# An attention and retrieval feed-forward kernel: all engines' instruction lists reordered in the first and in the last feed-forward step

### What does this kernel compute?

```python
h = h + _L0_ffn_ref(_layernorm(h), W_up, W_down, W_q, keys, down_embed, up_embed)

def _L0_ffn_ref(x, ...):
    q = einsum('btd,ed->bte', x, W_q).reshape(b, t, 2, 4, 64).transpose(2, 0, 1, 3, 4)
    sim = einsum('pbthn,hkpn->pbthk', q, keys)
    scores_xy, idx_xy = top_k(sim, 8)                 # per half
    all_scores = sx[..., :, None] + sy[..., None, :]  # 64 pairs per head
    scores, pk = top_k(all_scores, 8)
    indices = take_along_axis(all_idx, pk)            # of 1024 experts
    w = silu(einsum('btd,bthkd->bthk', x, down_embed[indices]) * softmax(scores))
    experts = einsum('bthk,bthkd->btd', w, up_embed[indices])
    dense = silu(x @ W_up.T) @ W_down.T
    return dense + experts
```

### What was edited?

In step 0 tile 2's residual sum, statistics and norm go ahead of tile 1's exponentials on VectorE, GpSimd and ScalarE, and on TensorE tile 2's transposes, its key scores and half of tile 1's dense up-projection go ahead of the counts that they followed. In `drain` the second count goes ahead of the wait for tile 10's sums, `w_copies` goes behind the silus, and the products are dealt out otherwise. One reordering also acts in every step from 0 to 10, the loop's included: ScalarE's `indices` is ahead of `pair_exps`.

```diff
 GpSimd, step
+                first = isinstance(t, int) and t == 0
+                if first:
+                    ffn_norm(2)
                 if b and c:
                     negatives(t + 1)
                 if b:
                     probabilities(t + 1, 0)
                     probabilities(t + 1, 1)
-                if a:
+                if a and not first:
                     ffn_norm(t + 2)
 VectorE, step
                 if b:
                     key_tops(t + 1, other)
+                if first:
+                    ffn_hid(2)
+                    ffn_stats(2)
+                    ffn_mean(2)
                 if c:
                     weights(t, 0)
...
-                if a:
+                if a and not first:
                     ffn_hid(t + 2)
 ScalarE, drain
-                silu(t, 0)
-                silu(t, 1)
+                for h in range(RH):
+                    silu(t, h)
+                last_silu(t, slot)
                 w_copies(t - 1)
-                silu(t, 2)
-                silu(t, 3)
-                last_silu(t, slot)
 ScalarE, step
+                if first:
+                    ffn_norm(2)
                 if b and c:
                     key_exps(t + 1, other)
+                    if first:
+                        fT_copy(2, slot)
+                    indices(t + 1)
                     pair_exps(t + 1, other)
-                    indices(t + 1)
                 if d:
                     w_copies(t - 1)
-                if a:
+                if a and not first:
                     ffn_norm(t + 2)
                     fT_copy(t + 2, slot)
+                if a:
                     sim_copy(t + 2, slot)
 TensorE, drain
-                down(slot, range(FC // 2))
+                down(slot, range(FC // 2 + 2))
+                pe.wait_ge(f_gate, 2 * t + 2)
+                count_less_rank(t, 1, 2)
                 pe.wait_ge(f_sum, 3 * t)
                 weights_T(t - 1)
-                down(slot, range(FC // 2, FC // 2 + 2))
-                pe.wait_ge(f_gate, 2 * t + 2)
-                count_less_rank(t, 1, 2)
                 pe.wait_ge(f_wh, 4 * t + 1)
                 count_less_rank(t, 2)
-                pe.wait_ge(f_wT, 2 * t)
-                up(t - 1, range(2), 6)
                 pe.wait_ge(f_wh, 4 * t + 2)
                 count_less_rank(t, 3, 2)
-                up(t - 1, range(2, 5), 6)
+                down(slot, range(FC // 2 + 2, FC))
+                pe.wait_ge(f_wT, 2 * t)
+                up(t - 1, range(3), 6)
                 pe.wait_ge(f_wh, 4 * t + 3)
                 last_weights_T(t, 2, True, False)
...
-                up(t - 1, range(5, EC), 6)
-                down(slot, range(FC // 2 + 2, FC))
+                up(t - 1, range(3, EC), 6)
 TensorE, step
+                first = isinstance(t, int) and t == 0
+                if first:
+                    f_T(2)
                 if c:
                     pe.wait_ge(f_wh, 4 * t + 2)
                     count_less_rank(t, 2)
+                if first:
+                    key_scores(2, slot)
+                    dense_up(1, other, 0)
...
-                if a:
+                if a and not first:
                     f_T(t + 2)
                 if c:
                     pe.wait_ge(f_wh, 4 * t + 3)
                     count_less_rank(t, 3)
-                if a:
+                if a and not first:
                     key_scores(t + 2, slot)
                 if b:
-                    dense_up(t + 1, other, 0)
+                    if not first:
+                        dense_up(t + 1, other, 0)
```

### What does the profiler show before the change?

One profiled execution on the slowest core, in us unless ns is written; L12 is line 12 of the kernel. 1 busy time (PEld: TensorE's weight loads), 2 busy tenths in 40 slices (PEclk: granted clock), 3 DMA queues, 4 the chain that ended last, 5 costly groups with the idle time before them and its releaser, 6 DMA issues.

```text
span 612.6 us, 14367 instructions
## 1 busy us (share of the span) xinstructions
PE 574.8 (94%) x4273; PEld 473.0 (77%) x4273; DVE 535.6 (87%) x1733; ACT 457.1 (75%) x1376; POOL 436.7 (71%) x510
## 2 busy tenths in 40 slices
PE   4787999999999999999997789999999999999978
PEld 3676898889988899988875566777777777777766
DVE  5885899989998999999869889999999999999873
ACT  4567988889887989888774756956966866866932
POOL 5774766766767667766626397897797798798771
PEclk9989999999999999999998979999999999999999
DMA  8930000000000000000001101101100102000000
GB/s 270 376 131 0 2 3 2 2 3 3 2 2 3 2 1 2 3 1 4 1 2 58 47 1 36 35 1 34 34 7 27 34 18 76 0 9 10 0 10 17
DMA packets 14463, 19.35 MB, mean 32 GB/s; under 512 B 1459, under 2 KB 12227, under 8 KB 13637
## 3 DMA queue, kind: packets, MB, share of 16 engines
q1 hardware_dynamic: 14404, 18.64, 9.0%
HBM read 12.87 MB, written 1.57 MB: 24 GB/s over the span
## 4 chain that ended last, share of the span: by engine, by line
PE 77%; DVE 8%; ACT 5%; POOL 3%; issue 3%; DMA 1%; SPq 0%; DVEq 0%; ACTq 0%; POOLq 0%
PE psum L1250 14%; PE psum L1447 7%; PE psum L1321 6%; PE psum L1473 6%; PE psum L1271 6%; PE psum L1467 5%; PE psum L1260 5%; PE psum L1294 5%; PE psum L1340 5%; PE psum L1281 5%; PE psum L1334 4%; PE psum L1454 3%; PE psum L1305 3%; PE psum L1461 2%; DMA oT<-patches 1%
## 5 line engine op out<-in xcount | busy, mean ns | idle before, releaser
L461 POOL TENSOR_TENSOR pxy<-epx 128x1024 f32<-128x1024 f32 x48 | 90.5, 1906 | 0.2 <-ACT epx L980 0.2
L370 POOL TENSOR_TENSOR pbias<-dist,slope 96x292 f32<-96x292 f32 x64 | 72.0, 1126 | 22.1 <-POOL kT L360 9.6
L475 POOL TENSOR_TENSOR wh<-wh 128x1024 f32<-128x1024 f32 x34 | 80.3, 2363 | 6.4 <-DVE wh L842 5.5
L355 POOL TENSOR_TENSOR rn<-rn,half 128x12 f32<-128x12 f32 x32 | 73.4, 2293 | 2.7 <-POOL rn L353 0.2
L842 DVE SCALAR_TENSOR_TENSOR wh<-psum,gsil 128x1024 f32<-128x1024 f32 x48 | 58.2, 1217 | 12.3 <-ACT gsil L1123 6.3
L1250 PE MATMUL psum<-Wq_sb,xnT_all 128*128 128x128 f32 x384 | 62.8, 287 | 3.2 <-ACT kT L948 2.3
L940 ACT ACTIVATE up_sb<-up_sb,rowmin 96x98 f32<-96x98 f32 (+1 forms) x128 | 51.7, 407 | 13.2 <-DVE rowmin L622 13.2
L1250 PE MATMUL psum<-Wkv_sb,aT_all 128*128 128x128 f32 x384 | 59.5, 278 | 0.0
L940 ACT ACTIVATE S<-S,rowmin 96x98 f32<-96x98 f32 (+1 forms) x128 | 51.7, 406 | 9.8 <-DVE rowmin L622 9.7
L1250 PEld LDWEIGHTS psum<-Wq_sb,xnT_all 128*128 128x128 f32 x384 | 51.7, 195 | 7.8 <-ACT qT L946 2.8
L827 DVE TENSOR_TENSOR pxy<-psum,pxy 128x2048 f32<-128x2048 f32 x24 | 53.8, 2281 | 0.0
(11 more groups left out here) (164 smaller groups left out, 1561.9 us busy)
## 6 DMA issues: line engine op xcount, KB each, us to landing
oTs<-oT SPq DMA_DIRECT2D x8, 512.0 KB, 3.5
Wkv_sb<-Wkv SPq DMA_DIRECT2D x2, 1024.0 KB, 11.2
oT<-patches SPq DMA_DIRECT2D x4, 384.0 KB, 5.8
out<-hid SPq DMA_DIRECT2D x12, 128.0 KB, 1.7
Wq_sb<-Wq SPq DMA_DIRECT2D x1, 1024.0 KB, 8.4
Wout_sb<-Wout SPq DMA_DIRECT2D x1, 1024.0 KB, 13.9
Wup_sb<-WupT SPq DMA_DIRECT2D x1, 1024.0 KB, 14.9
down_sb<-downT SPq DMA_DIRECT2D x1, 1024.0 KB, 16.2
```

The source lines that it names most:

```text
L355: nc.gpsimd.tensor_tensor(rn[:], rn[:], half[:, 0:4 * TPG], ALU.pow).then_inc(a_rn, 1)
L370: nc.gpsimd.tensor_tensor(pbias[:, hh, :], dist[:], slope[:, bass.ds(m * 2 + hh, 1)].broadcast_to([QB, SC]), ALU.mult).then_inc(a_bias, 1)
L461: nc.gpsimd.tensor_tensor(pxy[:, h], e[:, h * EX:(h + 1) * EX].unsqueeze(2).broadcast_to([P, EX, NKEY]), e[:, RH * EX + h * NKEY:RH * EX + ...
L475: nc.gpsimd.tensor_tensor(wh[:, into, :], wh[:, into, :], wh[:, other, :], ALU.add).then_inc(f_sum, 1)
```

### What were the times without the change?

| | |
|---|---|
| time, median of 3 | 612.5 us |
| the profiled execution's own time | 614.69 us |
| its span in the trace | 612.6 us |
| busy: PE, DVE, ACT, POOL | 574.8, 535.6, 457.1, 436.7 us |
| step 0 on PE (out_projection to out_projection) | 339.65 to 363.25 us |
| step 11 (`drain`) on PE | 589.93 us to the last matmul's end, 609.83 us |
| in `drain`: 16 matmuls of `up` / 24 transposes of `last_weights_T` / 2 copies of `w_copies` | 3.47 / 2.62 / 1.07 us |

### What happened to the run time?

About level: a run takes 0.29% less time than it did.

The changed kernel takes 610.84 us (median of 20 runs, 608.5 to 613.42) against 612.52 us (20 runs, 609.95 to 614.8). The ratio is 0.9971, with a 95% interval of 0.9957 to 0.9985: about 1.8 us less (the medians differ by 1.7 us), where 4.4 us had been forecast. The profiled execution has a span of 608.9 us.

What follows compares the result with a forecast made beforehand. TensorE was taken to bound the pipeline from step 1 on, silus and copies the last step. From 612.5 us, 1.4 (step 0), 2.7 (last step) and 0.3 (step 10) came off, giving 608.1 us, range 606.3 to 610.2 us.

Steps and rivals of the forecast that it cites:

- The last step: Last step (drain): silus and copies, then TensorE's products and transposes, bound it; end at 607.1 instead of 609.83 us, gain 2.7 us.
- VectorE's wait of 4 us for the second count: Last step: 4.02 us wait behind tile 10's sums; with an early count the weights start near 594.5, not 598.40 us.
- Step 0: Work fills TensorE's 3.55 us gap before tile 2's norm; TensorE could be 2.3 us ahead, 1.4 us counted as kept.
- the way to end not faster: Delayed exponentials push VectorE's step 1 gates by 1.5 us; late copies and TensorE's clock eat the rest: 613.5 us; slower 0.03.
- GpSimd's wait of 5.47 us for the best pairs: Step 0: this wait was to mostly hide tile 1's exponentials starting about 1.5 us later.
- Step 1: ScalarE's silus wait for VectorE's first gate (about 362.9 us), delaying copies for the up products, so 2.3 us isn't all kept.
- ScalarE's indices: New order worth nothing in the loop; in step 10 VectorE's 1.41 us wait for the indices goes, 0.3 us counted.

### Why was the prediction wrong in size, and right in direction?

**The cause of the gain.** The reordered last step is the whole of it: with it alone the kernel took 610.5 us against 612.42 (0.9969), as fast as with all edits (0.9971), and with the rest alone 612.37 against 612.66 (0.9998, where the interval of 0.998 to 1.0017 leaves room for 1.2 us of gain or 1.0 us of loss). In the old order TensorE idled for 2.0 us before the GpSimd sums of tile 10's weights came, and was nearly busy from there to the end; the new order moves two chunks of dense products and a count into that wait. At an equal clock the step falls from 19.76 to 18.85 us, 0.91 us. On top of that the granted clock fell behind that wait in one of the two traces of the old order: to a mean of 0.59 over 4.16 us, with 0.50 from 594.60 to 598.00 us, which made the step 21.44 us; in the other trace of the same instructions it stayed at 1.00, with 19.76 us. In all four traces of the new order it stayed at 1.00. The timed 1.9 us of the new last step alone lie between 0.91 and 2.59 us, so that a fall in some of the executions and not in others would account for it; that share is argued and not measured. An estimate can be had from the mean clocks of whole executions: the fall in that one trace is worth 0.0028 of it, and the new last step alone raised it by 0.0014 (0.9816 in 34 runs, 0.9830 in 11), and on top of the new step 0 by 0.0005 (0.9861 in 12 runs, 0.9866 in 20), as if the clock fell there in a fifth to a half of the executions. The Trainium skill (TensorE: Matmul & The Clock Gate, What's actually happening) has the array's clock set by how busy it has been, at 1.2 or 2.4 GHz. The trace agrees with the two levels (0.50 and 1.00 of full speed); but the 8 transposes of tile 10 took 1.67 us in one trace of the old order and 1.09 us in the other, after idle times of 1.97 and 1.96 us, so the idle time alone doesn't decide.

**The last step, forecast 2.7 us.** The forecast added up what would bound the new step: ScalarE's silus and copies, then TensorE's 6 products, 24 transposes, 10 and 16 products. The chain of the changed kernel runs over just these, and the traces of before and after give 2.59 us. So the path was right, and the size was right against the one trace that it was read from. But in that trace the clock had fallen: the term was mis-sized for the median, where it measured 1.9 us (interval 1.0 to 2.8). The forecast also counted on VectorE's wait of 4 us for the second count leaving the path. That wait hardly lay on it: in the trace of the old order whose clock stayed up, TensorE was busy for 4.08 of the 4.16 us behind the sums, with VectorE's wait in them. With the count alone put ahead of the sums VectorE had no such wait, and the step took 19.19 us, as with two chunks of products moved and a wait of 1.48 us kept.

**Step 0, forecast 1.4 us.** This is the step that failed. With the new step 0 (and ScalarE's new order of indices) alone the gain was 0.1 us, and 1.4 us lies outside the interval. The forecast had let TensorE enter step 1 2.3 us earlier, since VectorE's ranks (`nr`, which TensorE transposes first in step 1) lay ready that long, and held VectorE's own times fixed. They moved: the ranks came 1.77 us later against the start of the step, and TensorE entered step 1 0.47 us earlier. Tile 2's sum and statistics ahead of the first weights put the best pairs 0.85 us back; the norm ahead of the exponentials put GpSimd's two products another 0.43 us back (with the exponentials first again they came 0.41 us earlier); and with the norm gone from between GpSimd's products and its counts, GpSimd's next product started 0.17 us ahead of VectorE's subtraction (`dif`), which then took 2.28 instead of 1.21 us. The three add up to more than 1.77 us, as VectorE's waits shrank by the rest. With that product held back until the subtraction was done, the subtraction took 1.21 us again, the ranks came 1.07 us earlier and steps 0 and 1 took 46.20 instead of 47.01 us; the kernel's time, 610.68 us, doesn't show it beside the changed kernel's 610.84. The forecast had named this as the way to end not faster, later exponentials that push VectorE's gates of step 1 back by 1.5 us: the gates came 1.76 us later, but the exponentials had only 0.4 us of that. That GpSimd's wait of 5.47 us for the best pairs mostly hides the later exponentials held for 1.0 of their 1.4 us; the rest was handed on from GpSimd to VectorE, whose two-input operations stood behind GpSimd's. The Trainium skill (SBUF — State Buffer, SBUF: two separate sides and Who interferes with whom) says of a VectorE instruction with two inputs in SBUF against a GpSimd one that reads SBUF that whoever starts first holds the shared ports for its whole instruction. The trace agrees, with 1.21 against 2.28 us for one subtraction in the two orders.

**Step 1.** That part of TensorE's lead would be given back to ScalarE's silus and the copies behind them was right: step 1 took 23.88 instead of 22.67 us, 1.21 us, where 0.9 had been counted, and so more than the 0.47 us that TensorE had gained. It waited there 0.73 us for the copies.

**The clock in step 0.** In step 0 TensorE's old order had a gap of 3.55 us, and the granted clock over the step was 0.79 to 0.86 in four traces; with the new order it was 0.93 in two. Steps 0 and 1 took 46.27, 46.14, 47.41 and 47.36 us in four traces of the old order (mean 46.8) and 47.01 and 47.02 in two of the new. The mean clock of whole executions rose from 0.9816 (23 runs) to 0.9861 (12 runs) with the new step 0, and the time stayed: TensorE waits for VectorE's ranks at the end of step 0. A better clock was bought and not used.

**ScalarE's indices, forecast 0.3 us in step 10 and nothing in the loop.** Steps 2 to 10 took 203.14 and 203.16 us. In step 10 VectorE's wait of 1.41 us for the indices was gone, but its expert rows then took 2.38 instead of 0.90 us beside GpSimd's products, and ended at the same time in the step.

### What carries over to other kernels?

When work is pulled ahead to fill a gap of one engine, time again all that the engine needs at the end of the gap, with the pulled work counted on every engine that runs part of it, and look at what GpSimd and VectorE do at the same moment: here their order of start alone cost 1.07 of the 2.3 us that were to be won. Before a saving is read from one trace, compare the granted clock in that stretch with that of other executions; a stretch at half clock made this reordering look worth 2.6 us where it was worth 1.9 at the median.

### What did the runs show that was not expected?

- The same instructions after the same idle time of 1.96 and 1.97 us ran with a granted clock of 1.00 in one execution and 0.59 over 4.16 us in another: 19.76 against 21.44 us. In 34 executions of the kernel before the times lay between 610.49 and 614.76 us and the mean clocks between 0.986 and 0.978; a straight line through them falls by 1.0 us for each 0.003 of clock. How often the clock falls in that place was not measured directly.
- A comparison on GpSimd of 128 x 32 elements (`over`) took 0.29 us beside VectorE's match operations, 0.61 us beside its rows and 1.23 us beside its subtraction.
